# Tokenizer, recurrent layer and mixture of experts on one core: expert jobs in five groups, tables in pieces, other queues

**Trace summary.** One profiled execution on the slowest core, in us unless ns is written; L12 is line 12 of the kernel. 1 busy time (PEld: TensorE's weight loads), 2 busy tenths in 40 slices (PEclk: granted clock), 3 DMA queues, 4 the chain that ended last, 5 costly groups with the idle time before them and its releaser, 6 DMA issues. The chain is left out here.

```text
span 2384.5 us, 54828 instructions
## 1 busy us (share of the span) xinstructions
PE 2105.1 (88%) x20464; PEld 1419.4 (60%) x20464; DVE 1741.9 (73%) x3873; ACT 1380.9 (58%) x2556; POOL 1042.8 (44%) x1085
## 2 busy tenths in 40 slices
PE   1989899898998989989899899989985788999982
PEld 1556566565665656656566566656653566777861
DVE  3667858778587786867869688696886767666972
ACT  2556556666556565665666666566654655665640
POOL 4234362553615536154361543625432356434663
PEclk9999899998999989999899999999997899999995
DMA  4000110111101111011110111000002324336869
GB/s 147 21 21 28 35 41 8 41 41 35 41 8 41 41 35 41 8 41 41 38 38 10 39 41 41 34 16 34 21 22 87 89 92 123 112 107 193 262 199 241
DMA packets 77190, 152.42 MB, mean 64 GB/s; under 512 B 9420, under 2 KB 52728, under 8 KB 73480
## 3 DMA queue, kind: packets, MB, share of 16 engines
q1 hardware_dynamic: 61896, 107.83, 15.0%
q0 software_dynamic: 15040, 41.11, 4.9%
HBM read 88.39 MB, written 60.51 MB: 62 GB/s over the span
## 5 line engine op out<-in xcount | busy, mean ns | idle before, releaser
L407 PE MATMUL bank<-x_h,wah 128*128 128x384 f16 x1056 | 357.3, 338 | 21.9 <-DVE x_l L1044 21.4
L408 PE MATMUL bank<-x_l,wah 128*128 128x384 f16 x1056 | 357.4, 338 | 0.0
L409 PE MATMUL bank<-x_h,wal 128*128 128x384 f16 x1056 | 357.3, 338 | 0.0
L688 POOL TENSOR_TENSOR hid_l<-full,hid_h 128x384 f16<-128x384 f32 x192 | 183.5, 958 | 307.3 <-ACT hid_h L940 307.3
L407 PE MATMUL bank<-hid_h,wah 128*128 128x384 f16 x768 | 257.3, 335 | 24.0 <-issue 24.0
L938 ACT ACTIVATE full<-bank,col 128x384 f32<-128x384 f32 x384 | 220.8, 589 | 89.6 <-PE bank L409 88.0
L408 PE MATMUL bank<-hid_l,wah 128*128 128x384 f16 x768 | 257.1, 335 | 0.0
L409 PE MATMUL bank<-hid_h,wal 128*128 128x384 f16 x768 | 256.7, 334 | 0.0
L1477 POOL DMA_INDIRECT chosen_rows<-ey,goes_to x156 | 155.1, 994 | 192.2 <-ACT ey L1588 162.1
L674 POOL TENSOR_TENSOR pat_l<-raw,pat_h 128x2304 f16<-128x2304 f32 x24 | 109.4, 4558 | 279.8 <-ACT pat_h L933 279.8
L1712 DVE TENSOR_SCALAR clipped<-bank,job_b 128x256 f32<-128x256 f32 x312 | 136.3, 478 | 102.3 <-ACT eh_h L1579 101.3
(11 more groups left out here) (312 smaller groups left out, 6397.5 us busy)
## 6 DMA issues: line engine op xcount, KB each, us to landing
raw<-patches SPq DMA_DIRECT2D x24, 1152.0 KB
xs<-sorted_rows SPq DMA_DIRECT2D x78, 258.0 KB, 2.8
yt<-chosen_rows SPq DMA_DIRECT2D x32, 576.0 KB, 5.3
residual_dram<-hin SPq DMA_DIRECT2D x24, 384.0 KB, 3.0
staged<-residual_dram SPq DMA_DIRECT2D x32, 288.0 KB, 6.2
out<-ob SPq DMA_DIRECT2D x16, 289.0 KB
staged<-layer_weights SPq DMA_DIRECT2D x6, 768.0 KB, 4.4
out<-ob SPq DMA_DIRECT2D x16, 288.0 KB, 6.7
```

Source lines behind the costliest of these rows:

```text
L407: pe.matmul(o, wh, xh, start=(k == 0), stop=False)
L408: pe.matmul(o, wh, xl, start=False, stop=False)
L409: mm = pe.matmul(o, wl, xh, start=False, stop=(k == len(terms) - 1))
L688: pool.tensor_tensor(hid_l[:, k % CH, m, :], full[:, plan_full[stage, k, m][0], :], hid_h[:, k % CH, m, :], ALU.subtract).then_inc(S[stage ...
```

**Starting point.**

| | us |
|---|---|
| median of 3 runs | 2386.45 (2382.49 to 2390.94) |
| profiled execution, its time / its span | 2386.59 / 2384.5 |
| TensorE (PE) busy | 2105.1 (88%) |
| VectorE (DVE) busy | 1741.9 (73%) |
| ScalarE (ACT) busy | 1380.9 (58%) |
| GpSimd (POOL) busy | 1042.8 (44%) |

**Computes.**

```python
h = layer_norm(conv_16x16(x)) + positions               # 16 x 576 tokens, D = 256
h = attention(ffn(h)) + h                               # ffn 256 -> 1024 -> 256, gelu; 8 heads, windows of 64
h = ffn(h) + h
h = concat([cls_tok, h])                                # 577 tokens an image
h = h + min_gru(min_gru(layernorm(h)))                  # recurrent over the sequence
f = layernorm(h)
p = softmax(relu(f @ router_w1 + router_b1) @ router_w2 + router_b2)     # 6 experts
top_w, top_i = top_k(p, 2); w = softmax(top_w)
y_e = relu(relu(f @ w1_e + b1_e) @ w2_e + b2_e) @ w3_e + b3_e
return h + sum(w * y[top_i])
```

**Patch.** The rows are split at 12, 18 and 21 tiles (before: at 15), which makes five groups of jobs: the full jobs of the first 12 tiles, the rest of these, and three more. The halves that may be folded then stand at 16, 24, 28 and 32, against 20 and 32. The table of the full jobs (31 in place of 40) is computed in five pieces in the main part, behind the rank stages of tiles 13 to 17; the table of the other jobs in five pieces among the first jobs. Behind each weight part stands one stage of the drain in place of two, and three more stages of the last tile but one belong to the drain. The output has four buffers (of tiles of the main part that are free by then) in place of two. All queues of the main part are written anew; most stages keep their place, some neighbours are exchanged, and the numbers "ahead" and "behind" say at which tile a queue begins its round. The number of jobs, matmuls of the stages and bytes stays.

```diff
-A_TILES = 15
+SPLITS = (12, 18, 21)
+A_TILES = SPLITS[0]
 A_ROWS = TOP * (A_TILES * N + CLS)
 JOBS_FULL = -(-(A_ROWS - EXPERTS * (SLOTS - 1)) // SLOTS)
-JOBS_A = (A_ROWS - EXPERTS) // SLOTS + EXPERTS
-HALVES_A = A_TILES * N // (3 * QUARTER)
-PARTS = 3 * EXPERTS
-assert A_TILES * N % PATCHES == 0
+GROUPS_OF_JOBS = len(SPLITS) + 2
+PARTS = GROUPS_OF_JOBS * EXPERTS
+JOBS_ONCE = 24
+JOBS_AT = tuple((TOP * (a * N + CLS) - EXPERTS) // SLOTS + EXPERTS for a in SPLITS) + (JOBS,)
+HALVES_AT = (0,) + tuple(a * N // (3 * QUARTER) for a in SPLITS) + (HALVES,)
+assert all(a * N % PATCHES == 0 for a in SPLITS)
@@ ORDERS, "tensor" @@
-        layer("router1", 1, behind=0), token("mix", 1, 1, 2, ahead=1), layer("router2", 1, behind=0),
-        layer("rows", 1, behind=0), token("down1", 0, ahead=1), token("proj", 1, 0, 1, ahead=1), layer("rank", 1, behind=0),
-        token("proj", 1, 1, 2, ahead=1), token("conv", 0, 0, 1, ahead=2), layer("mean1", 0, behind=-1),
-        token("up1", 1, 0, 7, ahead=1), token("conv", 0, 1, 2, ahead=2), layer("var1", 0, behind=-1),
-        token("up1", 1, 7, 8, ahead=1), token("var", 0, ahead=2), layer("rstd1", 0, behind=-1),
-        token("down1", 1, 0, 1, ahead=1), layer("gru0", 0, 0, behind=-1), layer("gru0", 0, 1, behind=-1),
...
+        token("proj", 1, 0, 1, ahead=1), layer("rank", 1, behind=0), token("proj", 1, 1, 2, ahead=1),
+        token("conv", 0, 0, 1, ahead=2), layer("mean1", 0, behind=-1), token("up1", 1, ahead=1),
+        token("conv", 0, 1, 2, ahead=2), layer("var1", 0, behind=-1), token("down1", 1, 0, 1, ahead=1),
+        layer("rstd1", 0, behind=-1), token("var", 0, ahead=2), token("down1", 1, 1, 2, ahead=1),
+        layer("gru0", 0, 0, behind=-1), token("rstd", 0, ahead=2), token("conv", 1, 0, 1, ahead=2),
...
-FIRST_LEFT = (21, 8, 0)
+FIRST_LEFT = (21, 5, 0)
...
-WEIGHT_GAPS = (2, 2, 2, 2, 2, 2)
+WEIGHT_GAPS = (1, 1, 1, 1, 1, 1)
+TABLE_PARTS = 5
 EXPERT_STAGES = ("flip", "first", "second", "third")
-TAIL_STAGES = EXPERT_STAGES + ("tables", "weights", "pads", "open", "cls", "pair", "fold", "close")
+TAIL_STAGES = EXPERT_STAGES + ("tables", "weights", "pads", "open", "cls", "pair", "fold")
+
+
+def group_of(h):
+
+    return max(g for g in range(len(JOBS_AT)) if HALVES_AT[g] <= h)
...
-        yield entry if h != HALVES_A else entry[::-1][:1] + [("close", 0, 0, 1)] + entry[:1]
+        if h in HALVES_AT[1:-1]:
+            entry = [entry[-1], ("open", group_of(h), 0, 1), entry[0]]
+        yield entry
+
+
+def folds_by(it):
+
+    goal = 0.0
+    for g in range(len(SPLITS)):
+        a, b = JOBS_AT[g] + EXPERT_LAG3, JOBS_AT[g + 1] + EXPERT_LAG3
+        if it >= a:
+            goal = HALVES_AT[g] + (HALVES_AT[g + 1] - HALVES_AT[g]) * min(1.0, (it - a + 1) / (b - a))
+    return int(goal) + (1 if goal else 0)
 
 
 def tail_entries():
 
     drain = list(DRAIN)
-    yield "tables", 0, 0, 1
     for n in range(3 * M):
         yield "weights", n, 0, 1
         yield from drain[:WEIGHT_GAPS[n]]
         drain = drain[WEIGHT_GAPS[n]:]
-    late = [("tables", 1, 0, 1)] + [("pads", e, 0, 1) for e in range(EXPERTS)]
+    late = [("pads", e, 0, 1) for e in range(EXPERTS)]
+    tables = [("tables", p, 0, 1) for p in range(TABLE_PARTS)]
     folds = list(fold_entries())
     folded = 0
     for it, expert in expert_entries():
@@ -276,18 +299,18 @@
             yield e
             if drain and n % 2 == 1:
                 yield drain.pop(0)
-            elif not drain and late and n == 3:
+            elif not drain and tables and n == 1:
+                yield tables.pop(0)
+            elif not drain and late and n == 3 and len(tables) < TABLE_PARTS:
                 yield late.pop(0)
-        if it >= JOBS_A + EXPERT_LAG3:
-            goal = 1 + HALVES_A * (it - JOBS_A - EXPERT_LAG3 + 1) // (JOBS - JOBS_A)
-            while folded < min(goal, HALVES_A):
-                yield from folds[folded]
-                folded += 1
+        while folded < min(folds_by(it), HALVES_AT[-2]):
+            yield from folds[folded]
+            folded += 1
     for e in folds[folded:]:
         yield from e
...
-                                if k == A_TILES:
-                                    dve.tensor_copy(base_a[:], base[:])
+                                if k in SPLITS:
+                                    dve.tensor_copy(base_at[:, SPLITS.index(k), :], base[:]).then_inc(E["snapped"], 1)
...
+                        def full_tables(part):
+
+                            n, s = JOBS_FULL, EXPERTS - 1
+                            at_j, e_j, row_j = jobs[:, 0:n], job_e[:, 0:n], job_row[:, 0:n]
+                            if part == 0:
+                                dve.wait_ge(E["snapped"], 1)
+                                step(dve.tensor_tensor(count_a[:], base_at[:, 0, :], first_row[:, 0, :], ALU.subtract))
+                                step(dve.tensor_tensor(over_a[:], jobs_wide(count_a[:], CUTS), over_jobs(cuts[:], EXPERTS), ALU.is_ge))
+                                step(dve.tensor_reduce(full_a[:], over_a[:], AX_X, ALU.add))
+                            elif part == 1:
+                                step(dve.tensor_scalar(full_a[:], full_a[:], -1.0, None, ALU.add))
+                                step(dve.tensor_tensor_scan(until_a[:], ones_s[:, 0:EXPERTS], full_a[:], 0.0, ALU.mult, ALU.add))
+                                step(dve.tensor_scalar(skip_a[:], full_a[:, 0:s], -float(SLOTS), float(CAP), ALU.mult, ALU.add))
+                            elif part == 2:
+                                step(dve.tensor_tensor(past_a[:], jobs_wide(at_j, s), over_jobs(until_a[:, 0:s], n), ALU.is_ge))
+                                step(dve.tensor_reduce(e_j, past_a[:], AX_X, ALU.add))
+                                dve.tensor_copy(expert_i[:, 0:n], e_j).then_inc(E["tables"], 1)
+                            elif part == 3:
+                                step(dve.tensor_tensor(moved_a[:], past_a[:], over_jobs(skip_a[:], n), ALU.mult))
+                                step(dve.tensor_reduce(row_j, moved_a[:], AX_X, ALU.add))
+                                dve.scalar_tensor_tensor(row_i[:, 0:n], at_j, float(SLOTS), row_j, ALU.mult, ALU.add).then_inc(E["tables"], 1)
+                            else:
+                                biases(0, n)
+
+                        def other_tables(part):
+
+                            a, n, s, last = JOBS_FULL, JOBS - JOBS_FULL, PARTS - 1, len(SPLITS)
+                            at_j, e_j, row_j, late_j = (x[:, a:] for x in (job_at, job_e, job_row, late))
+                            flat_l, flat_s, flat_c = (x.rearrange("p a e -> p (a e)") for x in (length[:], start_row[:], counts[:]))
+                            if part == 0:
+                                dve.wait_ge(E["snapped"], len(SPLITS))
+                                dve.tensor_tensor(pad[:], jobs_wide(base[:], 2), over_jobs(spot[:, 0, :], EXPERTS), ALU.add).then_inc(E["padded"], 1)
+                                step(dve.tensor_copy(base_at[:, last, :], base[:]))
+                                step(dve.tensor_tensor(counts[:], base_at[:], first_row[:, 0:last + 1, :], ALU.subtract))
+                                step(dve.tensor_tensor(over[:], jobs_wide(flat_c, CUTS), over_jobs(cuts[:], (last + 1) * EXPERTS), ALU.is_gt))
+                                dve.tensor_copy(ends[:, 0, :], full_a[:])
+                                step(dve.tensor_reduce(ends[:, 1:, :].rearrange("p a e -> p (a e)"), over[:], AX_X, ALU.add))
+                            elif part == 1:
+                                dve.tensor_copy(length[:, 0, :], full_a[:])
+                                step(dve.tensor_tensor(length[:, 1:, :], ends[:, 1:, :], ends[:, 0:last + 1, :], ALU.subtract))
+                                dve.tensor_copy(start_row[:, 0, :], first_row[:, 0, :])
+                                step(dve.scalar_tensor_tensor(start_row[:, 1:, :], ends[:, 0:last + 1, :], float(SLOTS), first_row[:, 1:, :], ALU.mult, ALU.add))
+                                step(dve.tensor_tensor_scan(until[:], ones_s[:], flat_l, 0.0, ALU.mult, ALU.add))
+                                step(dve.tensor_tensor(skip[:], flat_s[:, 1:PARTS], flat_s[:, 0:s], ALU.subtract))
+                                step(dve.scalar_tensor_tensor(skip[:], flat_l[:, 0:s], -float(SLOTS), skip[:], ALU.mult, ALU.add))
+                                step(dve.tensor_scalar(last_job[:], until[:, s:PARTS], -1.0, None, ALU.add))
+                                step(dve.tensor_scalar(at_j, jobs[:, a:], last_job[:, 0:1], None, ALU.min))
+                            elif part == 2:
+                                step(dve.tensor_tensor(past, jobs_wide(at_j, s), over_jobs(until[:, 0:s], n), ALU.is_ge))
+                                step(dve.tensor_tensor(moved[:], past, over_jobs(turns[:], n), ALU.mult))
+                                step(dve.tensor_reduce(e_j, moved[:], AX_X, ALU.add))
```

(131 more changed lines are left out.)

208 lines of the change are left out of this document (56 added, 152 removed).

**Outcome.** Change in run time: -1.1%.

The kernel after took 2359.09 us (median of 4 runs, 2354.79 to 2362.94) against 2385.17 us for the kernel before (2382.49 to 2390.94): ratio 0.9888, 95% interval 0.987 to 0.9907, so 26 us less where 34 were forecast. The profiled execution took 2362.44 us, its span is 2360.2 us, 24.3 us under that of before.

What follows compares the result with a forecast made beforehand. TensorE was taken to bound the main part and to be starved between main part and expert jobs and at the end. End net 26 us, tail start 12, openings 4: 2386 - 26 - 12 + 4 = 2352 us, range 2334 to 2376.

Steps and rivals of the forecast that it cites:

- Eight halves fewer at the end, 36 us: Behind the last job: five groups leave 4 halves to fold, not 12; at 4.5 us a half, 36 us less.
- help a little: End of the kernel: four output buffers in place of two ease VectorE's 23.0 us of waits a little; no separate size.
- The eight halves cost TensorE 10 us among the jobs: Among the jobs, where TensorE is full: the eight halves' matmuls, 1.2 us each, move there and cost 10 us.
- the openings 4 us: Among the jobs: two more group openings, GpSimd waiting for a fold load and holding back the scatter, 2 us each, 4 us.
- The first table and one drain stage in place of two, 12 us: Start of the tail: no 8.1 us wait for expert_i, and dense work brought forward over the starved 40 us; 12 us gained.
- Larger tables, hidden: On VectorE: the larger tables were claimed to be hidden, with no cost in the sum.
- The main part's order, 0 give or take 10 us: Main part: its queue order is shuffled without less work, so worth 0, give or take 10 us.

**Why the prediction was right in its time, and where its steps failed.**

The main cause of the 26 us is the grouping of the jobs: behind the last job 4 halves of the output are left to be folded in place of 12, and the stretch from the last job's start to the end fell from 84.0 to 48.4 us. With five groups and four output buffers alone the kernel took 2361.97 us against 2384.76 us, 22.8 us less. The second cause is the new order of the main part's queues: alone it took 2376.44 us against the same 2384.76 us, 8.3 us less. These add up to 31 us, 5 more than were measured. About 4 us of the difference is an idle ending that the kernel after has and these two kernels have not (last section); what is left is within the spread of the runs.

- **Eight halves fewer at the end, 36 us.** The size came out, 35.6 us in the profiles, but with some luck. Without the idle endings the stretch is 39.9 us shorter: some 33 us by the grouping, since with three groups put back, all else as after, it took 80.8 us (76 without its idle ending), and some 7 us by the four output buffers, which the prediction had only as "help a little". The idle ending took 4 us of it back. So the eight halves alone were priced 3 us too high (4.5 us a half, measured 4.1), and the buffers and the ending, neither with a number of its own, made it up.
- **The eight halves cost TensorE 10 us among the jobs, the openings 4 us.** The sum is right: 14.3 us between the 31st and the last job. The parts were somewhat off. TensorE was busy 7.7 us longer there (256.61 against 248.87 us), not 10. The price of 1.2 us a half was read in a stretch with a granted clock of 0.50; among the jobs, at 0.98, the 54 matmuls more (nine halves by this cut) took 6.2 us, 0.7 us a half. TensorE was idle 6.6 us longer (8.2 against 1.6 us), not 4. Of that, 3.4 us are waits of folds for their pair sums (5.0 against 1.6 us; the two longest, 2.4 and 1.7 us, stand right behind the opening of a group), and 1.8 us a wait for a job's rows near the third opening. The fold's matmuls from the 31st to the last job, after and then before:

```profile
L1682 PE MATMUL bank<-idf,ys 96*128 96x96 f32 x156 | 18.4, 255 | 5.0 <-POOL ys L1611 5.0
```
```profile
L1554 PE MATMUL bank<-idf,ys 96*128 96x96 f32 x102 | 12.2, 258 | 1.6 <-POOL ys L1483 1.6
```

  In the same stretch of the kernel after GpSimd waited 10.4 us for fold loads against 3.5 before, and ScalarE 6.3 us for rows to be scattered so that its buffer came free, a wait that before does not have. The waits of the kernel after, 2047 to 2311.8 us:

```profile
POOL ys L1611 <- DMA staged<-residual_dram: 10.4, 3, 7.1
...
ACT ey L1716 <- DMA chosen_rows<-ey,goes_to: 6.3, 1, 6.3
```

- **The first table and one drain stage in place of two, 12 us.** This step failed: from the last tokenizer product to the 31st job the kernel after took 7.0 us longer (239.7 against 232.7 us). An 8.1 us wait for the table was read as time to be won. With the table back in the tail the kernel took 2355.65 us, not more than the 2359.09 us with it in the main part, and the first job began only 1.4 us later after the last tokenizer product: other work in the same stretch, the weight loads and a serial chain of recurrent layer stages, held TensorE nearly as long. With two stages behind each weight part again the stretch up to the 31st job grew by 10.5 us, but the kernel took 2363.3 us, 4.2 us more, which the intervals do not separate from nothing.

  The three changes at the start of the tail (table, stages behind the weights, three more stages in the drain) were never worth 12 us together, and their sign depends on the queues beside them. With the new queues and three groups in both, that stretch took 234.4 us with them and 240.3 us without, 5.9 us less, and the medians were 2367.98 and 2376.44 us, the output buffers' share included. With the old queues and five groups in both, the 31st job began at 2061.1 us with them and at 2052.3 us without, and the medians were 2370.3 and 2361.97 us (0.9923 and 0.9895, with overlapping intervals). By these single profiles the 7.0 us of the kernel after are the new queues' 7.6 us (25 matmuls more behind the last tokenizer product), the larger tables' 5.3 us (239.7 against 234.4 us with three groups), and the 5.9 us gained by the three changes. Neither the three added drain stages by themselves nor the new queues and five groups without the three changes were tried, so which of the three gains or loses stays open.
- **Larger tables, hidden.** Not hidden. A table operation of the late jobs has 1363 elements and not 646, and takes 1.57 in place of 0.83 us; there are five of these, and with two smaller ones VectorE has 4.7 us more to do. With three groups the first thirty jobs took 198.7 us, with five 203.2 us, 4.5 us more; with the old queues 191.5 us against 188.5 before, 3.0 us more. Rows of the kernel after and of before, 1800 to 2100 us:

```profile
L1379 DVE TENSOR_TENSOR moved<-hin,turns 128x1363 f32<-128x1363 f32 x1 | 1.6, 1578 | 0.0
```
```profile
L1669 DVE TENSOR_TENSOR moved<-past,turns 128x646 f32<-128x646 f32 x1 | 0.8, 835 | 0.0
```

- **The main part's order, 0 give or take 10 us.** The gain of 8 to 11 us by the medians lies at the edge of that band, and its kind was not looked for. The prediction counted work and waits, of which the new order has no less. What it changes is the granted clock of TensorE. With the old queues put back alone the kernel took 2370.3 us against 2359.09 us. The two ran the same 16469 or 16470 matmuls up to the last tokenizer product: at 0.97 with the new order against 0.94 with the old one, with 25.3 us less busy time, 10.4 us more idle, 14.9 us less in all. In both orders the clock falls to 1.2 GHz (0.50) after a stretch in which TensorE had little to do, and comes back to 2.4 GHz once it is dense again. It falls about as often, 23 to 27 times in each of the eight kernels. In the new order it is back sooner: TensorE stood at half clock for 106 us in all (6% of the stretch) against 212 us (12%). Twenty-five us of each kernel around the same exchange, old order (the kernel before) first, then new:

```profile
715.00:720.00 5.00, 4.78 (x203) 3.61 (x199) 4.65 (x11) 4.40 (x6) 1.24 (x1) 1.00 0.01 3
720.00:725.00 5.00, 1.22 (x15) 0.91 (x14) 4.82 (x10) 2.12 (x5) 4.27 (x2) 0.77 0.39 116
725.00:730.00 5.00, 3.54 (x20) 1.73 (x18) 4.76 (x15) 1.60 (x3) 0.00 (x0) 0.50 0.48 202
730.00:735.00 5.00, 5.00 (x27) 3.39 (x26) 4.76 (x13) 4.68 (x9) 3.76 (x5) 0.71 0.08 28
735.00:740.00 5.00, 4.94 (x38) 3.34 (x37) 3.89 (x9) 3.16 (x7) 4.18 (x7) 1.00 0.15 53
```
```profile
710.00:715.00 5.00, 3.64 (x171) 2.85 (x171) 4.84 (x10) 0.83 (x2) 3.80 (x2) 1.00 0.01 3
715.00:720.00 5.00, 1.94 (x8) 0.81 (x8) 4.79 (x11) 3.97 (x8) 1.71 (x1) 1.00 0.45 122
720.00:725.00 5.00, 4.44 (x20) 2.54 (x21) 4.64 (x15) 3.09 (x5) 1.12 (x1) 0.66 0.55 196
725.00:730.00 5.00, 5.00 (x39) 3.56 (x38) 4.73 (x13) 3.49 (x9) 3.73 (x7) 1.00 0.06 21
730.00:735.00 5.00, 4.74 (x89) 3.42 (x86) 5.00 (x5) 3.46 (x8) 4.67 (x5) 1.00 0.19 64
```

  Half clock is not all lost time. TensorE was busy for 152 of these 212 us and for 96 of the 106 us; half of the difference, 28 us, is an estimate of what the clock adds to its busy time, close to the 25.3 us measured. And of the 25.3 us only 14.9 came out of the elapsed time: VectorE is busy 4.6 to 4.8 of each 5 us through the thin stretches in both orders, so it probably sets the pace there, which no run tries by itself. The Trainium skill, page "TensorE: Matmul & The Clock Gate", section "Part 1: The HAM clock gate", says that the array's clock follows how busy it has been, activity releasing the throttle; by that, the trace agrees, with 1.22 us busy in the 5 us in which the clock fell and 5.00 in those in which it came back. Its section "Terms" puts the penalty at about the throttled time times the share of clock withheld, which for 106 us is an estimate of 53 us here; the measurement, 25.3 us of busy time and 14.9 us of elapsed time, decides.

So the time came out close, 2359 against 2352 us, with errors that partly cancel. In the profiles the start of the tail missed by 19 us (12 us not gained, 7.0 us added, in which the larger tables are), and the main part's order paid 10.0 us of it, a gain that the prediction did not have.

**What to carry to other kernels.**

When the end of a kernel waits for data that only its last jobs complete, cut the jobs so that less depends on the last of them, and price it from both sides: the stretch that goes, and the same work where the engine is full, at the clock it has there. A wait seen in a starved stretch is worth nothing until the waits behind it are looked at too; compare stages by landmarks of equal work, counted in matmuls. When only the order of a queue changes, compare TensorE's busy time for the same matmuls and the granted clock, not the waits alone.

**What was not expected of the hardware.**

In four of the eight profiled kernels the span goes on for some 5 us after the last store has landed, in the other four for about 1 us. DMA share in 40 slices of the last 9.2 us of the kernel after, and of the last 5.1 us with groups and buffers alone:

```profile
DMA  4999721000000699800000000000000000000000
```
```profile
DMA  9799999996530000000000000199999700000000
```

After, 22 slices of 0.23 us are empty, 5.1 us; with groups and buffers alone 8 slices of 0.13 us, 1.0 us. No engine computes in the stretch, but GpSimd is not done. The trace of each kernel holds, beside what the rows count, a closing DRAIN on each engine, behind which the engines meet and the kernel ends. GpSimd's begins beside its last pair sum. In the kernel after that is at 2349.5 us, and it takes 10.5 us; SyncE, which waits for the last store, is ready at 2355.7 us, and GpSimd joins at 2360.0 us as the last. This DRAIN takes 10.5 us in all four kernels with the long ending, and 1.9 to 2.2 us in the other four, where the last store ends the kernel. The long ending is that of the four kernels that have one drain stage of the layer behind each weight part, the short one that of the four with two (before among them). Why the instruction takes five times as long in them is open; it hides about 4 us of what those kernels gained.
